# A graph network on one core: how the first layer's root product is laid out beside the edge counts

## The diff under test

Root blocks 0 to 5 are cut into single matmuls that are dealt out evenly to all 160 groups, chunk by chunk, and block 6 follows alone after the last group. ScalarE and GpSimd make the four features of the source digits, and GpSimd makes the code pattern, both of which VectorE made. The loads of x wait for the three edge loads. The first weight block is split ahead of the loop over the transposed features and not within it. Loops over groups on ScalarE and VectorE are written out.

```diff
...
-ROOT_ROUNDS = 6
-LEAD = ROUNDS - (T[0] - 1) * ROOT_ROUNDS
+
+
+
+ROOT_PASSES = 3 * (IN_CH // P) + 1
+CHUNK_STEPS = ROOT_PASSES
+ROOT_STEPS = len(CHUNKS) * CHUNK_STEPS
+BESIDE = (T[0] - 1) * ROOT_STEPS
...
+def steps_beside(g):
+
+    return range(g * BESIDE // GROUPS, (g + 1) * BESIDE // GROUPS)
+
+
+def group_of(step):
+
+    return next(g for g in range(GROUPS) if step in steps_beside(g))
...
-            sp.wait_ge(coded, 1)
+            sp.wait_ge(coded, 2)
...
+            pool.wait_ge(squared, 1)
+            pool.tensor_tensor(feats[:, 2, :], feats[:, 2, :], feats[:, 3, :], ALU.add).then_inc(coded, 1)
+            pool.wait_ge(coded, 1)
+            pool.memset(feats[:, 3, :], 1.0).then_inc(coded, 1)
+
+            psteps = Steps(pool, pool_step)
+            pthen = psteps.then
+            pool.iota(col_hi_i, [[2, P // DIGIT], [0, DIGIT]], base=0, channel_multiplier=0)
+            pthen(pool.iota(col_lo_i, [[0, P // DIGIT], [2, DIGIT]], base=0, channel_multiplier=0))
+            pool.tensor_copy(col_hi, col_hi_i)
...
+            pool.tensor_tensor(pattern.rearrange("p (s c) -> p s c", s=PATTERN_SUBS),
+                               col_code.unsqueeze(1).broadcast_to([P, PATTERN_SUBS, P]),
+                               is_sub.unsqueeze(2).broadcast_to([P, PATTERN_SUBS, P]), ALU.mult).then_inc(pattern_made, 1)
...
+            act.wait_ge(edges_in, 48)
             act.dma_start(x_sb[:, 0:X_FIRST, :],
...
+            act.wait_ge(digits_made, 1)
+            nc.scalar.activation(feats[:, 0, :], digit_hi, ACT.Copy)
+            nc.scalar.activation(feats[:, 1, :], digit_lo, ACT.Copy)
+            nc.scalar.activation(feats[:, 2, :], digit_hi, ACT.Square)
+            nc.scalar.activation(feats[:, 3, :], digit_lo, ACT.Square).then_inc(squared, 1)
...
+            high_w0(0, own_fill(0, 0))
...
-                if k == 2:
-                    high_w0(0, own_fill(0, 0))
...
-            high_embeddings(0)
...
+            def evict(g):
+
+                act.wait_ge(group_counted, g + RING_CREDIT + 1)
+                act.wait_ge(group_added, g + TMP_CREDIT - TMP + 1)
+                nc.scalar.activation(win_tmp[g % TMP], trio[:, 1, g % 2, 0:WIN_COLS], ACT.Copy).then_inc(group_evicted, 1)
...
+            for g in range(GROUPS):
+                for t in range(T[0] - 1):
+                    if g == group_of(t * ROOT_STEPS) + 1:
+                        high_embeddings(t)
+                    if 0 < t < T[0] - 1 and g == group_of(t * ROOT_STEPS + CHUNK_STEPS) + 1:
+                        high_w0(t + 1, own_fill(0, t + 1))
+                    for c in range(len(CHUNKS)):
+                        if g == group_of(t * ROOT_STEPS + (c + 1) * CHUNK_STEPS - 1) + 1:
+                            take_first_root(t, c)
+                if g % BATCH == 0 and g // BATCH + 1 < BATCHES:
+                    source_rows(g // BATCH + 1, (g // BATCH + 1) % 2)
+                evict(g)
+            take_first_root(T[0] - 2, len(CHUNKS) - 1)
+            high_embeddings(T[0] - 1)
...
-            then(V.tensor_scalar(digit_lo, src_lo, DIGIT - 1, None, ALU.bitwise_and))
-            V.tensor_copy(feats[:, 0, :], digit_hi)
-            V.tensor_copy(feats[:, 1, :], digit_lo)
-            V.tensor_tensor(feats[:, 2, :], digit_hi, digit_hi, ALU.mult)
-            then(V.tensor_tensor(feats[:, 3, :], digit_lo, digit_lo, ALU.mult))
-            then(V.tensor_tensor(feats[:, 2, :], feats[:, 2, :], feats[:, 3, :], ALU.add))
-            V.memset(feats[:, 3, :], 1.0).then_inc(coded, 1)
+            V.tensor_scalar(digit_lo, src_lo, DIGIT - 1, None, ALU.bitwise_and).then_inc(digits_made, 1)
...
-            V.tensor_tensor(col_rest, col_hi, col_hi, ALU.mult)
-            then(V.tensor_tensor(col_code, col_lo, col_lo, ALU.mult))
...
+            low_w0(0, own_fill(0, 0))
...
-                if k == 3:
-                    low_w0(0, own_fill(0, 0))
...
-            low_embeddings(0)
...
+            for it in range(ROUNDS):
+                firsts = first_of(it * RING, RING)
+                for slot in range(RING):
+                    g = it * RING + slot
+                    add_group(g, slot, firsts[slot])
+                    if g + RING < GROUPS:
+                        hot_rows(g + RING, slot)
+                    for t in range(T[0] - 1):
+                        if g == group_of(t * ROOT_STEPS) + 2:
+                            low_embeddings(t)
+                        if 0 < t < T[0] - 1 and g == group_of(t * ROOT_STEPS + CHUNK_STEPS) + 2:
+                            low_w0(t + 1, own_fill(0, t + 1))
+            low_embeddings(T[0] - 1)
...
+            def root_step(step):
+
+                t, n = divmod(step, ROOT_STEPS)
+                c, n = divmod(n, CHUNK_STEPS)
+                c0, cw = CHUNKS[c]
                 if n == 0:
-                    embeddings(t)
-                done, steps = n - GAP, SLOTS - GAP
-                if done >= 0:
-                    for i in range(done * len(PASSES) // steps, (done + 1) * len(PASSES) // steps):
-                        first_pass(t, i, root_bank)
-                if n == SLOTS - 1:
-                    pe.wait_ge(emb_split, t + 1)
-                    first_types(t, root_bank).then_inc(root_ready, 1)
+                    if c == 0:
+                        embeddings(t)
+                    if t:
+                        pe.wait_ge(first_taken, len(CHUNKS) * (t - 1) + c + 1)
+                if n < len(PASSES):
+                    k, ph, pw = PASSES[n]
+                    M.matmul(trio[:, 0, c, 0:cw], split0[t % 2][:, k, pw, :], h_a[:, ph, k, c0:c0 + cw],
+                             start=(n == 0), stop=False)
+                else:
+                    if c == 0:
+                        pe.wait_ge(emb_split, t + 1)
+                    M.matmul(trio[:, 0, c, 0:cw], emb_ws[t % 2][0:EMB_ROWS, :], hot_type[0:EMB_ROWS, c0:c0 + cw],
+                             start=False, stop=True).then_inc(first_ready, 1)
...
-            pe.wait_ge(h0_lo, FULL - 1)
-            pe.wait_ge(raw_used, own_fill(0, 0) + 1)
-            for n in range(len(PASSES)):
-                if n == len(PASSES) - 3:
-                    pe.wait_ge(h0_lo, FULL)
-                    embeddings(0)
-                first_pass(0, n, root_bank)
-            pe.wait_ge(emb_split, 1)
-            first_types(0, root_bank).then_inc(root_ready, 1)
...
+            pe.wait_ge(h0_lo, FULL)
+            for g in range(GROUPS):
+                pe.wait_ge(main_hot, g + 1)
+                pe.wait_ge(src_hot, g // BATCH + 1)
+                pe.wait_ge(group_evicted, g + BANK_CREDIT - 1)
+                count(g % RING, g % 2).then_inc(group_counted, 1)
+                if g % BATCH == 0 and g // BATCH + 2 < BATCHES:
+                    source_products(g // BATCH + 2)
+                for step in steps_beside(g):
+                    root_step(step)
+            for step in range(BESIDE, T[0] * ROOT_STEPS):
+                root_step(step)
...
```

More of the change, by code:

```diff
@@ L395, in gnn_kernel @@
         coded, codes_in, pattern_made = sem("coded"), sem("codes_in"), sem("pattern_made")
-        first_taken = sem("first_taken")
+        first_ready, first_taken, digits_made, squared = sem("first_ready"), sem("first_taken"), sem("digits_made"), sem("squared")
+        masks_made, pool_step = sem("masks_made"), sem("pool_step")
         group_counted, group_evicted, group_added = sem("group_counted"), sem("group_evicted"), sem("group_added")
@@ L563, in _ @@
             join(1)
+            pool.wait_ge(squared, 1)
[7 more added lines that the diff above has]
+            pool.tensor_copy(col_hi, col_hi_i)
+            pthen(pool.tensor_copy(col_lo, col_lo_i))
+            pool.tensor_tensor(col_rest, col_hi, col_hi, ALU.mult)
+            pthen(pool.tensor_tensor(col_code, col_lo, col_lo, ALU.mult))
+            pthen(pool.tensor_tensor(col_rest, col_rest, col_code, ALU.add))
+            pthen(pool.tensor_scalar(col_rest, col_rest, -0.25, 1.0, ALU.mult, ALU.add))
+            pool.wait_ge(masks_made, 1)
+            pool.tensor_scalar(col_hi, col_hi, is_code[:, 0:1], is_code[:, 2:3], ALU.mult, ALU.subtract)
+            pool.tensor_scalar(col_lo, col_lo, is_code[:, 1:2], zero, ALU.mult, ALU.add)
+            pthen(pool.tensor_scalar(col_rest, col_rest, is_code[:, 3:4], zero, ALU.mult, ALU.add))
+            pthen(pool.tensor_tensor(col_hi, col_hi, col_lo, ALU.add))
+            pthen(pool.tensor_tensor(col_code, col_hi, col_rest, ALU.add))
+            pool.tensor_tensor(pattern.rearrange("p (s c) -> p s c", s=PATTERN_SUBS),
+                               col_code.unsqueeze(1).broadcast_to([P, PATTERN_SUBS, P]),
+                               is_sub.unsqueeze(2).broadcast_to([P, PATTERN_SUBS, P]), ALU.mult).then_inc(pattern_made, 1)
             join(2)
@@ L602, in high_w0 @@
                 if 2 <= o < T[0] + 2:
-                    act.wait_ge(root_ready, o - 1)
+                    act.wait_ge(first_ready, len(CHUNKS) * (o - 1))
```

(58 more changed lines are left out.)

## What the kernel has to compute

```python
h = jnp.maximum(_layernorm(x, axis=-1), 0.0)             # 1250 nodes x 768
h = jnp.concatenate([h, node_emb[node_type]], axis=-1)   # x 896
for w_rel, w_root, b in layers:                          # three layers
    # 40000 edges, sorted by dst, three relations
    xw = jnp.einsum('nd,rde->rne', h, w_rel)
    msg = xw[edge_type, src]
    count = segment_sum(one_hot(edge_type), dst)
    msg = msg * inv[dst, edge_type][:, None]             # 1 / count
    h = relu(segment_sum(msg, dst) + h @ w_root + b)
out = x + h
```

## Baseline

| what | value |
|---|---|
| median of three runs | 1582.85 us (1582.82 to 1582.91) |
| the profiled execution | 1580.79 us, span 1579.1 us |
| TensorE busy | 1502.2 us (95%) |
| VectorE busy | 764.6 us (48%) |
| ScalarE busy | 377.6 us (24%) |
| GpSimd busy | 23.6 us (1%) |
| TensorE's share of the chain that ended last | 92% |

### One profiled run, no edit

The page is one execution under the profiler, slowest core; times in us unless marked ns, Lnnn a source line. Parts: engine busy times, 40 slices in busy tenths (PEclk is TensorE's granted clock), DMA queues, the critical chain, the costliest instruction groups (busy, mean ns, idle before and its releaser), DMA issues.

```text
span 1579.1 us, 25115 instructions
## 1 busy us (share of the span) xinstructions
PE 1502.2 (95%) x8678; PEld 850.9 (54%) x8678; DVE 764.6 (48%) x1493; ACT 377.6 (24%) x624; POOL 23.6 (1%) x32
## 2 busy tenths in 40 slices
PE   1599999999999999999999999999999999999997
PEld 1334445555555555555555555556565555656564
DVE  6777776356636746853333434342524233333313
ACT  4777773110121112221111111111121111111110
POOL 0400000000000000000000000000000000000000
PEclk9989999999999999999999999999999999999998
DMA  6000000233123221212020202021201102020100
GB/s 224 24 1 24 13 24 1 85 104 117 47 79 117 64 84 35 71 41 67 20 67 20 66 20 66 23 64 38 65 3 54 46 27 72 0 72 16 30 16 16
DMA packets 97594, 79.92 MB, mean 51 GB/s; under 512 B 5158, under 2 KB 86004, under 8 KB 97536
## 3 DMA queue, kind: packets, MB, share of 16 engines
q1 hardware_dynamic: 88560, 71.47, 14.8%
q10 hardware_dynamic: 8976, 7.68, 1.5%
HBM read 74.79 MB, written 3.84 MB: 50 GB/s over the span
## 4 chain that ended last, share of the span: by engine, by line
PE 92%; DVE 3%; ACT 2%; issue 1%; DMA 1%; DVEq 0%; ACTq 0%; SPq 0%; POOL 0%
PE trio L1599 24%; PE pair L1573 24%; PE trio L1447 17%; PE trio L1517 12%; PE trio L1591 8%; PE trio L1401 3%; PE pair L1411 1%; PE trio L1507 1%; PE trio L1453 1%; ACT late L624 1%; DVE part L927 1%; DMA h_a<-in_edge_type_dram 1%; PE trio L1632 0%; ACT late L676 0%; ACT win_more L667 0%
## 5 line engine op out<-in xcount | busy, mean ns | idle before, releaser
L1599 PE MATMUL trio<-counts,late 128*128 (+4 forms) x2160 | 382.5, 339 | 0.0
L1599 PEld LDWEIGHTS trio<-counts,late 128*128 (+2 forms) x2160 | 211.1, 98 | 169.0
L1447 PE MATMUL trio<-h_a,w_split 128*128 128x416 f16 x1512 | 295.5, 344 | 2.1 <-DVE h_a L1004 2.1
L1095 DVE SCALAR_TENSOR_TENSOR late<-pair,sc,late 128x384 f16<-128x384 f32 x120 | 74.2, 618 | 292.0 <-ACT late L766 290.2
L1447 PEld LDWEIGHTS trio<-h_a,w_split 128*128 128x128 f16 x1512 | 143.3, 98 | 120.8 <-issue 15.8
L1573 PE MATMUL pair<-w_split,h_b 128*128 128x384 f16 (+1 forms) x1260 | 205.7, 326 | 0.0
L1517 PE MATMUL trio<-counts,h_b 128*128 128x416 f16 (+3 forms) x1080 | 190.7, 339 | 0.0
L766 ACT ACTIVATE late<-pair,sc 128x384 f16<-128x384 f32 x120 | 69.6, 580 | 448.8 <-PE pair L1573 448.8
L1573 PE MATMUL pair<-w_split,h_a 128*128 128x384 f16 (+1 forms) x1080 | 176.5, 326 | 0.0
L1280 DVE SCALAR_TENSOR_TENSOR part<-trio,sc,inv 128x416 f32<-128x416 f32 (+1 forms) x108 | 70.4, 652 | 206.3 <-PE trio L1599 203.8
L1573 PEld LDWEIGHTS pair<-w_split,h_b 128*128 (+2 forms) x1260 | 126.6, 100 | 78.5
(11 more groups left out here) (187 smaller groups left out, 990.0 us busy)
## 6 DMA issues: line engine op xcount, KB each, us to landing
w_split<-in_L_gnn_w_rel_dram SPq DMA_DIRECT2D x42, 448.0 KB, 3.8
late<-in_L_gnn_w_rel_dram SPq DMA_DIRECT2D x36, 256.0 KB, 3.3
w_split<-in_L_gnn_w_rel_dram SPq DMA_DIRECT2D x21, 384.0 KB, 3.0
late<-in_L_gnn_w_rel_dram SPq DMA_DIRECT2D x18, 384.0 KB, 3.2
late<-in_L_gnn_w_rel_dram SPq DMA_DIRECT2D x18, 192.0 KB, 2.9
h_b<-in_x_dram SPq DMA_DIRECT2D x6, 576.0 KB
out_dram<-h_b ACTq DMA_DIRECT2D x6, 576.0 KB
h_b<-in_L_gnn_w_root_dram SPq DMA_DIRECT2D x1, 3136.0 KB, 15.7
```

Of the source, the lines that this page charges most:

```text
L1095: V.scalar_tensor_tensor(out=lo, in0=pair[0:rows, bank, 0:RELS * P], scalar=c_(l, M_SCALE)[0:rows], in1=hi, op0=ALU.mult, op1=ALU.subtract ...
L1447: M.matmul(bank(c)[:, 0:cw], split0[o % 2][:, k, pw, :], h_a[:, ph, k, c0:c0 + cw], start=(n == 0), stop=False)
L1599: last = M.matmul(trio[:, slot, c, 0:cw], msgs[pm][0:rows, bass.ds(j, 1), r * P:(r + 1) * P].rearrange("p j e -> p (j e)"), counts[0:rows, ...
```

## A guess before measuring

TensorE was taken to bound the kernel from the counts on, with loads, VectorE, ScalarE and feature transposes before. Counts stage 9 us plus front 8 us made 17 us saved: 1566 us, range 1558 to 1575.

## Measured

New time over old: 0.9865, so faster.

The kernel after takes 1561.19 us (median of four runs, 1560.65 to 1561.59) against 1582.84 us before: a ratio of 0.9865, 95% interval 0.9848 to 0.9882, so 21.7 us less.

The account below looks back on a forecast made before the run.

Parts of the forecast that it names:

- the shorter front: Ahead of the counts: earlier edges and less VectorE work move the front some 7 us, the weight split about 1 more: 8.
- the denser counts: Counts stage with its lone block: root matmuls dealt into the groups were to give about 9 us.
- what the place of block 0 gives: Ahead of the groups: little is won, since one-hot rows wait for the last zeroing and TensorE idles where block 0 ran.
- The term for the counts: 160 groups 78 us, six blocks 62 us, together 140 at full clock; with about 10% losses 150 to 155 us.
- the reason given, that ScalarE must first zero the counts: Before normalization: ScalarE zeroes four count parts in 13.10 us, only behind the keys, so the front moves some 7 us, not 12.
- splitting the first weight block ahead of the loop: In the front, at the loop over transposed features: the weight split leaving the loop gives about 1 us more.
- The rival that ended on the other side: Front gains nothing (late x and root weights, GpSimd's joins delayed), single matmuls stall groups: 1587 us; chance of slower 0.04.

## Afterwards

### Why the prediction was right, and where its terms were off

**The direction, the time and the two places of the gain were right, the sum partly by luck.** 1566 us was forecast, with a range of 1558 to 1575; the kernel takes 1561.2. Both parts, the shorter front (all that lies ahead of the counts) and the denser counts, were named, and they add up: with the front alone the kernel took 1577.0 us, with the root layout alone 1567.9 us, against 1582.8 before and 1561.2 with both. The savings of 5.75 and 14.9 us make 20.6 of 21.7 us. But the 17 us forecast were added up from steps of which several were wrong and partly made up for each other. The traces show 20.5 us up to the degrees: 7.05 us until the transposed features are done and 9.2 us from the first count to the degrees (forecast: 8 and 9), and 4.3 us between these two (forecast: nothing).

**The main cause is the root layout.** From the first one-hot rows to the degrees the traces show 177.4 us before and 163.4 us after; 163.5 us with the layout alone and 177.7 us with the front alone. In this stage TensorE stood for 11.5 us before and for 2.9 us after, and was busy for 165.9 us before and 160.5 after, at a higher clock. Two losses of the old layout went; each was put back alone into the kernel after:

- At each border between blocks ScalarE took three chunks, 0.70 to 0.73 us each, between the evictions of the next groups, just while TensorE had no root matmul to do. TensorE was busy for 2.44 of 4.00 us at the border near 122 us and stood for 7.8 us at all five; behind three of them its clock then fell to half. With the old order of passes put back, six blocks still spread over all groups, the counts stage grew by 12.1 us and the kernel took 1576.5 us. Of this, 5.6 us are TensorE standing at the borders; the rest is mostly lower clock, at the start (half until about 80 us, the first three groups being without root work there) and behind one border. Chunk by chunk, each take falls in the time in which TensorE works on the other two chunks.
- The first 16 groups had no root work beside them and took 18.2 us, and the clock was 0.50 between 95 and 100 us, at their end. With these put back alone, the stage grew by 8.0 us and the kernel took 1568.8 us; 7.5 us of it are TensorE busy for longer, at half clock until past 90 us.

Together these are 20.1 us, more than the 14.0 us by which the stage shrank, so they do not price the two losses of the kernel before one by one. Both of these kernels start their counts at half clock with little work for TensorE, which the kernel before did not: there block 0 ran first, and the clock was 1.00 from 75 to 90 us. And one cost came in with the change: the lone block now costs about 10.1 us behind the last group, where before it ran partly in a wait for the zeroed counts. No run measured the price of that place: with the lone block moved to the front the kernel took 1561.4 us, the same, but it ran into a new wait of 2.72 us for the node types, on a block that started at a low clock.

**The step that failed: what the place of block 0 gives.** The prediction held that little is won where block 0 of the root product ran alone, ahead of the groups, because the first one-hot rows wait for the last zeroing. The rows do wait: they start 74.36 - 69.33 = 5.0 us after the last features before and 67.79 - 62.28 = 5.5 us after them now. But before, TensorE was still at block 0 then, and the first count came 11.8 us behind the features (69.33 to 81.17). Now it comes 7.6 us behind them (62.28 to 69.84). With the root layout alone, where the one-hot rows start at 74.06 us, the first count came at 76.60 us and not 81.17. These 4.3 us were left out, and they account for most of the gap between 17 us forecast and 21.7 measured. The wait that looked like idle time was not the last to end: TensorE was.

**The term for the counts came out right by two errors that cancel.** Forecast were 140 us of matmuls at full clock and about 10% for clock and waits as before, so 150 to 155 us for 160 groups with six blocks, and 10 us for the lone block. The first count to the end of the last group took 151.3 us (69.84 to 221.16), and the lone block 10.1. But the losses nearly went, about 3 us in all: in the 145.6 us behind the start TensorE was busy for 144.73 us at a granted clock of 1.00, and the start took 5.9 us at 0.61. So the work at full clock is about 148 us (estimated as 144.73 + 5.86 x 0.61) and not 140. The forecast priced every root matmul by three that took 0.54 us; right behind source rows two take 0.46 us instead of 0.35, and before, three took 0.64 us there. Over 80 pairs of groups that is some 9 us, an estimate.

**The front was sized a little high, and its limit was another: 8 us forecast, 6.6 seen at the one-hot rows.** The edges landed in 2.9 us, where 4 to 5 were forecast, and VectorE's work from the edges to its first maximum shrank by 7.1 us (16.2 to 9.1), as forecast. The normalization started 7.9 us earlier, near the 7 us forecast, but not for the reason given, that ScalarE must first zero the counts (13.1 us from the end of the keys). VectorE's variances ended last in both kernels: at 40.0 us before, with ScalarE free at 35.7, and at 31.2 us after, with ScalarE free at 29.6. VectorE gained 13 us up to its first maximum and lost 4.7 of them at once: GpSimd took that maximum up at 18.46 us, although its inputs were there at 13.79. That the forecast shift came out is luck in this step. Loading x at once again cost 3.2 us in time and 3.8 us at the start of the normalization, and not the 6.2 us by which the edges came later; there the zeroing did end last. The rest, 38.34 us against 42.48 before, came from the features and the pattern. And splitting the first weight block ahead of the loop, forecast to give about 1 us, gave none: the loop waited for the scale before too (1.54 us; 2.06 now), and the split now takes 1.04 us ahead of the first features. From the start of the normalization to the first features it is 13.0 us after (34.54 to 47.58) and 11.8 before (42.48 to 54.27); the loop itself became 0.4 us shorter (54.27 to 69.33 before, 47.58 to 62.28 after).

**The rival that ended on the other side did not come about.** It forecast 1587 us: x and the root weights land late, GpSimd's pattern delays its maxima over partitions, and single root matmuls between waits stall the groups. VectorE took up x (at 20.8 us) and the root weights (at 34.4 us) without a wait, and TensorE was busy for 144.73 of 145.60 us in the groups. GpSimd was indeed late with the first maximum, by 4.7 us, though the pattern comes only behind it; as ScalarE was not free before 29.6 us, only some 1.6 us of this showed in VectorE's 31.2 us.

Open remains a scatter in the front: kernels with the same front started their one-hot rows between 67.8 and 69.7 us, although their normalization started between 33.8 and 34.9. Their traces show where it arises: GpSimd's second maximum starts between 44.0 and 45.2 us and ScalarE's weight split behind it between 45.5 and 46.8, and in the loop over the features ScalarE waits 1.8 to 2.7 us for the transposes. What makes these differ was not tested.

### What to carry to other kernels

Work that is laid beside a pipeline to fill it has its own hand-overs: look at what the filler's borders ask of the other engines, and deal it out in pieces whose hand-over falls while other pieces run. When a block is taken out of a place where another engine also waits, ask which of the two waits ended last before writing the place off as idle. And put each half of a change back alone, on one stretch of the trace that starts behind the other half: here the stages of kernels with the same layout agreed to 0.3 us, one trace each, while the whole times of one kernel scattered by 1 to 3.5. And when a sum comes out right, check its terms one by one: here a bare sum that was 8 us too small and a loss that did not come made up for each other.

### What the runs showed of the hardware

GpSimd stood for 7 to 9 us when it changed between ordinary operations and the maximum over partitions, in both directions and with its inputs ready. The kernel after, GpSimd's timeline:

```profile
18.46 0.37 POOL L577 PARTITION_ALL_REDUCE few<-few  x1 [8.97 <-issue]
27.52 1.01 POOL L582 TENSOR_TENSOR h_a<-h_a 80x500 f16<-80x500 f16 x1 [8.68 <-issue]
...
51.70 9.65 POOL L611 TENSOR_TENSOR h_b<-late,h_b 128x768 f16<-128x768 f32 x6 [7.00 <-ACT h_b L677]
```

The maximum's inputs were written by 13.8 us and the features' squares by 14.0 us, yet GpSimd took them up at 18.46 and 27.52 us; the first input of the third line was there at 47.67 us. With the new front alone in the kernel before, these waits were 8.88, 9.17 and 6.90 us. Where the inputs themselves came late the change cost little or nothing: in the kernel before, the first maximum started 0.14 us behind its inputs, 15.5 us after the last ordinary operation. The Trainium skill, "GPSIMD Engine Reference", section 2.1 (Instruction dispatch), says that the first call of a freshly loaded kernel pays a load of its code of some 6 us that no instruction in the profile shows. The waits here are longer, and stand on the way back to ordinary operations as well; whether they are code loads was not tested.

In the kernel after, TensorE's granted clock was 0.50 in the stretch from 62.3 to 67.8 us, in which it stood, and 1.00 from 75 us on. In the kernel before it fell to 0.50 between 95 and 100 us, at the end of the 16 groups that ran alone, in which TensorE was busy for 15.69 of 18.20 us. The Trainium skill, "TensorE: Matmul & The Clock Gate", Part 1, says that there are two clocks, and that the default is the low one, from which activity releases the engine. The trace agrees: two root matmuls took 0.69 us at 71.7 us and 0.35 us at 77.3 us.
